# Feed-forward weights through six half-size staging tiles instead of three full-size ones

## What was changed

Each piece becomes two halves, split along the columns, so a half has as many rows as the piece and each row is half as long. There are 24 halves and six staging tiles of 384 KB, the same bytes in all. Before, two loads are issued at the start, and turn n issues load n+2 (after the landing of placement n-1) and then placement n. After, six loads are issued at the start, and turn m issues placement m and then load m+6, which waits for the landing of placement m. TensorE and ScalarE wait for both halves of a piece.

```diff
@@ -48,7 +48,8 @@
     UNIT_RING = 8
     PIECES = 4
     N_WEIGH = 3 * PIECES
-    STAGES = 3
+    HALVES = 2 * N_WEIGH
+    STAGES = 6
     DOWN_ROWS = -(-NI // PIECES)
 
 
...
@@ -187,7 +188,7 @@
         hh, hl = sb("hh", UNIT_RING, P, dt=F32R), sb("hl", UNIT_RING, P, dt=F32R)
         low_sums, inexact, general = sb("low_sums", N_WEIGH), sb("inexact", 1), sb("general", 1, dt=I32)
         spill = sb("spill", DOWN_ROWS * D, dt=U8)
-        stage = [sb(f"stage{j}", DOWN_ROWS * D) for j in range(STAGES)]
+        stage = [sb(f"stage{j}", DOWN_ROWS * D // 2) for j in range(STAGES)]
 
         stats = [sb(f"stats{b}", TB, 6) for b in range(CHUNKS)]
         mv = [sb(f"mv{b}", TB, 2) for b in range(CHUNKS)]
...
@@ -309,19 +310,26 @@
 
             sources = [src.rearrange("(c p) i -> p c i", p=P) for src in (gate_t, up_t, down_t)]
 
-            def stage_view(n):
-                rows = piece_rows(n)
-                width = (gate, up, down)[n // PIECES].shape[2]
-                return stage[n % STAGES][:, 0:(rows.stop - rows.start) * width].rearrange("p (c i) -> p c i", i=width)
-
-            def load_piece(n):
-                if n >= STAGES:
-                    sp.wait_ge(piece_in[n - STAGES], 16)
-                sp.dma_start(stage_view(n), sources[n // PIECES][:, piece_rows(n), :]).then_inc(staged[n], 16)
-
-            def place_piece(n):
-                sp.wait_ge(staged[n], 16)
-                sp.dma_start((gate, up, down)[n // PIECES][:, piece_rows(n), :].bitcast(F32), stage_view(n)).then_inc(piece_in[n], 16)
+            def half_move(m):
+
+                n = m // 2
+                rows, tile, src = piece_rows(n), (gate, up, down)[n // PIECES], sources[n // PIECES]
+                width = tile.shape[2]
+                cols = slice(m % 2 * (width // 2), (m % 2 + 1) * (width // 2))
+                count, width = rows.stop - rows.start, cols.stop - cols.start
+                view = stage[m % STAGES][:, 0:count * width].rearrange("p (c i) -> p c i", i=width)
+                return src[:, rows, cols], view, tile[:, rows, cols]
+
+            def load_half(m):
+                if m >= STAGES:
+                    sp.wait_ge(half_in[m - STAGES], 16)
+                src, view, _ = half_move(m)
+                sp.dma_start(view, src).then_inc(staged[m], 16)
+
+            def place_half(m):
+                _, view, place = half_move(m)
+                sp.wait_ge(staged[m], 16)
+                sp.dma_start(place.bitcast(F32), view).then_inc(half_in[m], 16)
 
             load_x(PREFIX)
             sp.dma_start(vecs[:, :, :], vecs_in.rearrange("p (n c) -> p n c", c=C)).then_inc(vec_in, 16)
@@ -335,12 +343,12 @@
             load_ctx(OWN)
             sp.dma_start(fsc[:, :, :], ffn_scales.rearrange("p (n i) -> p n i", i=NI)).then_inc(fsc_in, 16)
             sp.dma_start(dsb[:, :], down_s.to_broadcast([P, D])).then_inc(dsb_in, 16)
-            for n in range(STAGES - 1):
-                load_piece(n)
-            for n in range(N_WEIGH):
-                if n + STAGES - 1 < N_WEIGH:
-                    load_piece(n + STAGES - 1)
-                place_piece(n)
+            for m in range(STAGES):
+                load_half(m)
+            for m in range(HALVES):
+                place_half(m)
+                if m + STAGES < HALVES:
+                    load_half(m + STAGES)
             for t in range(TB):
                 after(sp, "oadd", t, OWN)
                 sp.dma_start(out[t * P:(t + 1) * P, :], xres[OWN][:, t, :]).then_inc(stored, 16)
@@ -552,8 +560,8 @@
             first_up = [s for s, _ in PE_STEPS].index("up0")
             for s, b in PE_STEPS[:first_up]:
                 step(s, b)
-            for n in range(N_WEIGH):
-                pe.wait_ge(piece_in[n], 16)
+            for m in range(HALVES):
+                pe.wait_ge(half_in[m], 16)
             after(pe, "general", 0, OWN)
             needs_general = pe.value_load(general[0:1, 0:1], min_val=0, max_val=1)
             with pe.If(needs_general == 0):
@@ -706,7 +714,8 @@
                     act.activation(hh[:, ring(n), :], h[:, ring(n), 0, :], ACT.Copy).then_inc(done["high"], 1)
                 elif name == "weigh":
 
-                    act.wait_ge(piece_in[n], 16)
+                    act.wait_ge(half_in[2 * n], 16)
+                    act.wait_ge(half_in[2 * n + 1], 16)
                     if n:
                         after(act, "weigh", n - 1, b)
                     words = (gate, up, down)[n // PIECES][:, piece_rows(n), :].rearrange("p a b -> p (a b)")
```

More of the change, by code:

```diff
@@ L207, in decoder_layer @@
         w_in = {n: sem(f"{n}_in") for n in ("wr", "wk", "wv", "wo")}
-        staged = [sem(f"staged{n}") for n in range(N_WEIGH)]
-        piece_in = [sem(f"piece_in{n}") for n in range(N_WEIGH)]
+        staged = [sem(f"staged{m}") for m in range(HALVES)]
+        half_in = [sem(f"half_in{m}") for m in range(HALVES)]
         vec_in, role_here, fsc_in, dsb_in, stored = sem("vec_in"), sem("role_here"), sem("fsc_in"), sem("dsb_in"), sem("stored")
```

## The computation

```python
x = x + attn(layernorm(x))      # RWKV: k, v, r projections, wkv recurrence, layernorm, gate, Wo
x = x + wkv(xw, xu, layernorm(x), ctx_2048)   # the recurrence again, over the context
z = layernorm(x)                # feed-forward, hidden 512, inter 1408
g = einsum('th,ih->ti', z, gate_w) * gate_s
u = einsum('th,ih->ti', z, up_w) * up_s
x = x + einsum('ti,hi->th', silu(g) * u, down_w) * down_s
```

## The kernel as it stood

| | |
|---|---|
| median of 3 runs | 157.62 us (156.44 to 158.18) |
| the profiled execution | 158.55 us, span 156.8 us on its slowest core (150.4 to 156.8 over the cores) |
| busy | PE 79%, DVE 73%, ACT 59%, POOL 16% |
| hardware DMA queue | 8,960 packets, 24.41 MB, 50.3% of 16 engines' span |
| chain that ended last | DMA 52%, PE 23%, SPq 15%, DVE 2%, ACT 2% |
| its placements | t_up<-t_stage 18%, t_gate<-t_stage 17%, t_down<-t_stage 9% |

### Profiler output for the unedited kernel

The page is one execution under the profiler, slowest core; times in us unless marked ns, Lnnn a source line. Parts: engine busy times, 40 slices in busy tenths (PEclk is TensorE's granted clock), DMA queues, the critical chain, the costliest instruction groups (busy, mean ns, idle before and its releaser), DMA issues.

```text
span 156.8 us, 2111 instructions; the slowest of 8 cores (150.4 to 156.8 us)
## 1 busy us (share of the span) xinstructions
PE 124.1 (79%) x678; PEld 101.1 (65%) x678; DVE 115.0 (73%) x249; ACT 92.8 (59%) x180; POOL 25.5 (16%) x42
## 2 busy tenths in 40 slices
PE   6677969995659999919999879032979999999940
PEld 6576858882548774319837637031969987999820
DVE  3874799999999999995565897042397893578940
ACT  3166078099806668893996642519729697478600
POOL 1397000057120029003001001001000010000000
PEclk9999999999999999987999999965599999999997
DMA  4599998985575647668593668494000000000022
GB/s 135 86 304 330 286 328 190 244 305 216 63 305 112 260 83 287 112 256 210 172 250 126 250 148 306 163 404 186 0 4 0 0 0 2 4 0 0 2 71 71
DMA packets 8973, 24.58 MB, mean 157 GB/s; under 512 B 1024, under 2 KB 2048, under 8 KB 8960
## 3 DMA queue, kind: packets, MB, share of 16 engines
q1 hardware_dynamic: 8960, 24.41, 50.3%
HBM read 15.24 MB, written 0.52 MB: 101 GB/s over the span
## 4 chain that ended last, share of the span: by engine, by line
DMA 52%; PE 23%; SPq 15%; DVE 2%; issue 2%; ACT 2%; DVEq 0%
DMA t_up<-t_stage 18%; DMA t_gate<-t_stage 17%; PE bank L537 14%; DMA t_down<-t_stage 9%; DMA t_stage<-in_gate_t 8%; PE dacc L545 7%; SPq L304 4%; SPq L307 4%; SPq L336 3%; SPq L320 2%; PE bank L461 1%; SPq L301 1%; ACT t_spill L715 1%; DVE t_states L941 1%; SPq L337 1%
## 5 line engine op out<-in xcount | busy, mean ns | idle before, releaser
L434 PE MATMUL bank<-t_mixk,t_wk 128*128 128x256 f32 x64 | 14.7, 383 | 4.9 <-DVE t_mixk L764 3.2
L379 POOL TENSOR_TENSOR t_rstd<-t_veps,t_minus_half 128x2 f32<-128x2 f32 (+1 forms) x9 | 5.7, 634 | 75.1 <-DVE t_veps L805 75.1
L434 PE MATMUL bank<-t_mixv,t_wv 128*128 128x256 f32 x64 | 14.6, 382 | 2.9 <-DVE t_mixv L764 2.9
L434 PEld LDWEIGHTS bank<-t_mixk,t_wk 128*128 128x128 f32 x64 | 11.9, 190 | 7.4 <-DVE t_mixk L764 2.2
L505 PE MATMUL bank<-t_wo,t_mixk 128*128 128x512 f32 x32 | 14.7, 600 | 1.2 <-DVE t_mixk L905 1.2
L537 PE MATMUL bank<-t_z,t_gate 128*128 128x256 f32 x88 | 14.3, 284 | 1.2 <-DVE t_z L970 1.2
L434 PEld LDWEIGHTS bank<-t_mixv,t_wv 128*128 128x128 f32 x64 | 11.9, 190 | 5.0 <-issue 1.8
L446 PE MATMUL dacc<-t_ident 128*128 128x128 f32 x88 | 13.5, 313 | 1.5 <-POOL t_minus_half L355 1.5
L537 PE MATMUL bank<-t_z,t_up 128*128 128x256 f32 x88 | 14.1, 282 | 0.0
L446 PEld LDWEIGHTS dacc<-t_ident 128*128 128x128 f32 x88 | 12.7, 225 | 2.0 <-POOL t_minus_half L355 1.5
L537 PEld LDWEIGHTS bank<-t_z,t_gate 128*128 128x128 f32 x88 | 12.1, 189 | 1.4 <-issue 1.3
(11 more groups left out here) (135 smaller groups left out, 273.5 us busy)
## 6 DMA issues: line engine op xcount, KB each, us to landing
t_stage<-in_gate_t SPq DMA_DIRECT2D x4, 704.0 KB, 12.9
t_gate<-t_stage SPq DMA_DIRECT2D x4, 704.0 KB, 7.1
t_stage<-in_up_t SPq DMA_DIRECT2D x4, 704.0 KB, 5.8
t_up<-t_stage SPq DMA_DIRECT2D x4, 704.0 KB, 7.3
t_stage<-in_down_t SPq DMA_DIRECT2D x3, 768.0 KB, 6.0
t_down<-t_stage SPq DMA_DIRECT2D x3, 768.0 KB, 6.8
t_xres<-in_x SPq DMA_DIRECT2D x4, 256.0 KB, 7.9
t_wk<-in_wk_t SPq DMA_DIRECT2D x1, 1024.0 KB, 10.2
```

Source lines behind the costliest of these rows:

```text
L434: last = pe.matmul(paired(b, s, p)[:, j, :], w[:, k, c * P:(c + 1) * P], src[:, k, :], start=(k == 0), stop=(k == C - 1))
```

## Timing with the edit

Slower: a run takes 9.3% more time than it did.

| | before | after |
|---|---|---|
| median of 6 runs | 157.62 us | 172.62 us |
| ratio | | 1.093, 95% interval 1.087 to 1.099 |
| profiled execution, its span | 158.55 us, 156.8 us | 174.71 us, 172.8 us |
| feed-forward starts, mean of 8 cores | 114.1 us | 127.4 us |
| hardware queue packets | 8,960 | 15,104 |

The forecast was 183 us with 173 to 190: the right direction, and just outside the range. In some executions the cores of a die show a lower granted clock and the time is some per cent longer; the ratio is taken from the others, and the profiled execution after is such a slower one.

What follows compares the result with a forecast made beforehand. The prediction took SyncE's loop of load, placement and landing as the bound: 33.5 + 18 x 5.1 = 125.3 us for its end instead of 99.52, 26 us later, hence 183 us, range 173 to 190 (turns of 4.5 to 5.5 us).

Steps and rivals of the forecast that it cites:

- the loop of load, placement and landing sets the end, and attention work moves with it: SyncE queue from about 34 us: its waits pass through ScalarE's weighing into the feed-forward; cycle near 7.8 us.
- one placement stays in flight and the number of turns doubles: SyncE loop: each following load waits for the placement just issued; 18 turns of half the transfer where there were 9.
- a turn of a half costs 5.1 us: SyncE loop: 0.4 us for the load's issue, 2.3 for half the transfer, 2.4 of fixed time.
- The turn that was read: Kernel before, 54.55 to 62.44 us: read as some 4.5 us of transfer and 3 us of start and landing.
- the window at 434 GB/s: DMA engines in the turn read: 0.00 for the first two microseconds, then 434 GB/s at share 1.04.
- 2.3 us for half the transfer: Transfer part of a half's turn in the SyncE loop, within the 5.1 us.
- the load of 1.5 KB that takes 3.0 us: A small load cited as evidence that start and landing, put at 3 us, don't shrink with the bytes.
- the feed-forward keeps its length: After the loop: tail and feed-forward keep their lengths, since ScalarE's order holds attention work behind the weighings.
- The strongest rival, that half a piece's turn costs half: SyncE loop: turns of 3.9 us, time about 156.5 us; no chance of its own, within 1% got 0.02.

## Review

### Why the direction was right and the size was wrong

**The cause.** The changed kernel is slower because its SyncE queue waits for the only placement in flight, and does so 18 times instead of 9. Each wait lets the DMA engines run dry: in the turn of a half looked at, they were busy for 9% of its first microsecond, and stood at 0.00 in the microsecond after its landing. With the same halves, tiles and rows, and each load merely issued one placement later, so that the wait is never for the newest placement, the kernel took 147.55 us instead of 172.62. The kernel with whole pieces and three tiles, each load one placement later, took 147.35 us. With the halves issued two and two and waited for as one, so 9 times, it took 150.76 to 157.66 us, beside 157.99 for the kernel before. The new order of placement and load alone, on whole pieces, gave 157.65 us, no change. So neither short rows nor the order explains any of the loss. The number of waits counts only by the time that each takes: with no loads in the loop, so that a placement took 2.5 us, a kernel with the same 18 waits took 147.35 us.

**Said: the loop of load, placement and landing sets the end, and attention work moves with it.** This held. On the profiled cores compared, the loop grew from 65.0 us (9 turns) to 81.5 us (18 turns). The start of the feed-forward moved by 13.3 us in the mean of the eight cores, from 114.1 to 127.4, and the median time by 15.0 us.

**Said: one placement stays in flight and the number of turns doubles.** This held; it is the mechanism above. The Trainium skill, DMA: Bandwidth & Descriptors, section Anatomy of one DMA, gives each DMA on the GpSimd path a fixed part that doesn't scale with its bytes. The transfers here are issued by SyncE, and their turns have such a part too, 1.2 to 1.4 us by the estimates below.

**Said: a turn of a half costs 5.1 us, of which 2.4 are fixed start and landing beside 0.4 for the load's issue.** This is the step that failed: the fixed part was taken about twice too long. Turns averaged 81.5 / 18 = 4.5 us. Without the first turn of each kernel, the averages are 7.5 us for a piece and 4.4 for a half; twice the short turn less the long one leaves 1.3 to 1.4 us that the halving doesn't shrink, the load's issue included, where the prediction had 2.8. The medians give much the same: a placement beside its load took about 7.2 us at 704 KB and 4.0 at 352 KB, so 3.2 us go with each half and only 0.8, with 0.4 for the load's issue, is left in both.

Two readings made it too long. The turn that was read isn't typical: its DMA engines stood at 0.00 until over 2 us after the load's issue, where after seven of the nine waited loads they were at work between 1.2 and 2.2 us, with shares of 0.70 to 1.07. And its 4.5 us of transfer is what the mean share makes of the turn, 0.57 of 7.9 us; so time in which only some of the engines worked was counted as fixed, though it shrinks with the size. The prediction read the window at 434 GB/s and passed over the slow start, where the engines are busy and move few bytes (68 and 90 GB/s in a whole piece, 118 in a half). That start comes with the load: without loads in the loop a half's placement took 2.5 us instead of 4.0. The prediction's 2.3 us for half the transfer was for this reason too short, about 3.1 by the same averages, and the two errors partly cancel (5.1 forecast, 4.4 measured). It also went from 3 us of fixed time to 2.4 without a reason; with 3 the forecast would have been further off. Nor did the load of 1.5 KB that takes 3.0 us bear out so large a fixed part: it was issued among larger ones at the start of the kernel, and a placement of 352 KB alone landed sooner.

**The sum with the right terms.** Eighteen turns of 4.5 us from 31.8 give a loop end near 113, not 125. The forecast had 26 us more than before; this is some 12 less, and the miss of 183 against 172.62 is 10. The start was off too, by 1.7 us on this core: the first half landed at 31.8 us, not 33.5, and its placement then took 6.3 us beside the queued loads. The range was said to stand for turns of 4.5 to 5.5 us. By the prediction's own sum its lower end gives 33.5 + 18 x 4.5 = 114.5, or 172.6 us, which is what was measured; that it comes out so close is luck, as the earlier start and the longer feed-forward below cancel.

**Said: the feed-forward keeps its length.** This held on half of the cores of the profiled execution. On those four the span was 167.3 us in the mean, 13.7 more than the 153.7 of the eight cores before, about what the later start of the feed-forward gives. On the other four the feed-forward ran at a granted clock of 0.81, below the upper level of 2.4 GHz, and took 39.6 us from its first matmul to its last vector instruction instead of 35.9. The thin stretch ahead of it isn't what sets these cores apart. From 113 to 122 us TensorE was busy for 2.5 of 9 us on core 5 and on core 7 alike, at 0.51 and 0.54, nearly the lower level of 1.2 GHz; core 7 then ran at 1.00 and core 5 at 0.81, and core 5 had shown 0.81 before, from 108 to 113 us. Where the 0.81 comes from is open, and so is its part in the last one or two microseconds of the slowdown.

**The strongest rival, that half a piece's turn costs half, was rightly given little:** 4.5 us, or 4.4 without the first turn, is well above 3.9, half of the 7.8 us turn.

### What to carry to other kernels

When a queue recycles buffers, ask how many transfers are in flight while it waits, before how large they are. Here three whole tiles with the wait moved back by one placement gave 147.35 us, and six half tiles whose wait is for the newest placement gave 172.62. To size a smaller transfer, take the windows of several whole turns and sort them into idle, busy at a low rate and busy at the full rate; here only the idle ones stayed the same, and one turn alone misled. The Trainium skill, DMA: Bandwidth & Descriptors, section Rules for kernel authors, says of overlap with compute to issue a DMA early and to wait for it late. The runs of 147.55 and 147.35 us, in which each wait is one placement later, agree with it.

### What the runs showed of the hardware that I had not expected

- Rows of half the length (15,104 packets for 8,960) cost nothing that shows: a piece in two halves, issued together and waited for as one, took a turn of 6.7 us in the mean of the cores, and a whole one 7.3.
- A load from HBM ahead of a placement costs the placement 1.5 us at 352 KB each (4.0 against 2.5 us). That is more than the 0.9 us that its bytes would take at the 406 GB/s of a turn's fast stretch, an estimate.
- With the wait moved back by one placement, so that two can be in flight, each took longer (5.2 us for 4.0), while the time between turns fell to about 3 us. The latency of one transfer says little of the rate of several.
- A kernel without loads in its loop, whose placements took only 2.5 us each, reached 147.35 us even with all 18 waits, the same as the kernels with two in flight. Near 147 us the transfers of the weights no longer bind: with the halves and the later wait the last one landed at 90 to 94 us, and the feed-forward started at 104.2.
